# A four-layer kernel on one core: the first attention's query pieces kept dense, its preparation joined with its loop

**Profile.** How to read it: one execution, slowest core, us unless ns; L and a number is a source line. 1 busy time by engine, 2 the same in 40 slices (tenths; PEclk the granted TensorE clock), 3 DMA queues, 4 the chain that set the end, 5 groups by cost and what they waited for, 6 DMA issues and landing times. The chain is left out here.

```text
span 3542.1 us, 64209 instructions
## 1 busy us (share of the span) xinstructions
PE 2912.3 (82%) x18753; PEld 1523.6 (43%) x18753; DVE 2040.3 (58%) x4206; ACT 1411.9 (40%) x3023; POOL 652.5 (18%) x487
## 2 busy tenths in 40 slices
PE   4699999999999998998657757699999979766775
PEld 2244444444444444443323323366666546333332
DVE  7467677767767676774546546244444420546644
ACT  3155555555555555555121111244444432121121
POOL 6211222221222221220312212000000000312321
PEclk8699999999999999999878878799999989878887
DMA  7434433433443433430100000111111100100000
GB/s 208 114 104 120 120 111 115 113 92 110 120 120 106 120 101 94 120 102 16 58 0 0 0 0 0 51 32 31 31 31 31 25 27 0 55 0 0 0 0 21
DMA packets 114573, 221.46 MB, mean 63 GB/s; under 512 B 12545, under 2 KB 78830, under 8 KB 113902
## 3 DMA queue, kind: packets, MB, share of 16 engines
q1 hardware_dynamic: 114286, 217.58, 22.0%
HBM read 167.11 MB, written 50.09 MB: 61 GB/s over the span
## 5 line engine op out<-in xcount | busy, mean ns | idle before, releaser
L589 DVE CUSTOM_DVE_ANT_0 masked<-ps_a,mask 112x750 f32<-112x750 f32 x1024 | 941.8, 936 | 396.8 <-PE ps_a L476 383.6
L549 ACT ACTIVATE probs<-ps_a 128x448 f32<-128x448 f32 (+1 forms) x1536 | 742.6, 542 | 549.7 <-PE ps_a L442 546.4
L476 PE MATMUL ps_a<-ks,q_row 96*112 96x375 bf16 x2048 | 530.3, 342 | 56.5 <-DVE part_max L589 33.1
L442 PE MATMUL ps_a<-q_sc,ks 99*128 99x448 bf16 (+1 forms) x1536 | 453.2, 360 | 50.6 <-ACT probs L549 30.3
L462 PE MATMUL ps_a<-probs,vp 128*32 128x224 f32 x6144 | 378.1, 364 | 1.3 <-ACT probs L549 0.9
L476 PEld LDWEIGHTS ps_a<-ks,q_row 96*112 96x112 bf16 x2048 | 221.9, 133 | 325.3 <-issue 263.7
L1858 DVE CUSTOM_DVE_ANT_0 f_masked<-ps_c,f_mp 112x432 f32<-112x432 f32 x256 | 145.5, 605 | 222.7 <-PE ps_c L1710 220.3
L442 PEld LDWEIGHTS ps_a<-q_sc,ks 99*128 99x128 bf16 (+1 forms) x1536 | 132.8, 100 | 282.2 <-issue 232.3
L226 POOL CAST k_piece<-kv_t 64x1500 bf16<-64x1500 f32 x32 | 45.7, 1428 | 1056.4 <-ACT kv_t L218 1056.4
L205 PE MATMUL ps_a<-ctx_t,wkv 128*128 128x375 f32 x512 | 197.0, 510 | 42.1 <-PEq L266 24.9
L462 PEld LDWEIGHTS ps_a<-probs,vp 128*32 128x32 f32 x6144 | 163.0, 110 | 159.1 <-issue 58.3
(11 more groups left out here) (287 smaller groups left out, 3984.2 us busy)
## 6 DMA issues: line engine op xcount, KB each, us to landing
ctx_t<-in_ctx_t SPq DMA_DIRECT2D x32, 1500.0 KB, 10.3
ks<-k_scr SPq DMA_DIRECT2D x64, 562.5 KB, 5.1
mask<-in_mask SPq DMA_DIRECT2D x64, 328.1 KB, 5.8
k_scr<-k_piece SPq DMA_DIRECT2D x32, 562.5 KB, 8.3
k_scr<-k_piece SPq DMA_DIRECT2D x32, 375.0 KB, 8.3
f_context<-in_ctx_t SPq DMA_DIRECT2D x32, 375.0 KB, 3.2
q_row<-q_scr SPq DMA_DIRECT2D x32, 336.0 KB, 5.7
q_sc<-q_scr SPq DMA_DIRECT2D x32, 336.0 KB, 6.5
```

Source lines behind the costliest of these rows:

```text
L442: mm = pe.matmul(out, ks[par][:, j, at], q_sc[par][:, j], start=True, stop=not with_mask)
L476: mm = pe.matmul(ps[0:2 * L, bank + i, 0:SC], q_row[which][:, j, h, gp * 2 * L:(gp + 1) * 2 * L], ks[which][0:SROWS, j, at], start=True, s ...
L549: act.activation(probs[t % 2][0:n, i], ps[0:n, k % SCORE_BANKS, 0:PW] .rearrange("p (h n) -> p h n", h=2), ACT.Exp).then_inc(probs_done, 1)
L589: dve.tensor_tensor_reduce(out=masked[:, u % 2], in0=two_banks(bank, 2 * L), in1=in_two(mask[which][:, c * SU:(c + 1) * SU]), scale=1.0, s ...
```

**Timings so far.**

| | us |
|---|---|
| median of 3 runs (3537.30 to 3543.28) | 3539.97 |
| the profiled execution | 3543.89 |
| its span | 3542.1 |
| PE busy | 2912.3 (82%) |
| DVE busy | 2040.3 (58%) |
| ACT busy | 1411.9 (40%) |
| POOL busy | 652.5 (18%) |
| mean granted clock of TensorE | 0.912 |

**Computes.**

```python
q = hidden_state @ Wq + bq
k = encoder_hidden_state @ Wk + bk
v = encoder_hidden_state @ Wv + bv
q = q.reshape(b, l, KVH, GROUPS, HD).transpose(0, 2, 3, 1, 4)
k = k.reshape(b, s, KVH, HD).transpose(0, 2, 1, 3)
v = v.reshape(b, s, KVH, HD).transpose(0, 2, 1, 3)
scores = jnp.einsum('bkgld,bksd->bkgls', q, k) * scale
scores = scores + encoder_attention_mask[:, :, None, :, :]
attn = jax.nn.softmax(scores, axis=-1)
out = jnp.einsum('bkgls,bksd->bkgld', attn, v)
```

**Modification.**

**Queries are kept dense.** `qp` holds the three pieces without zero columns, 64 partitions x 3 x 896, in two buffers of their own. ACT's, DVE's and POOL's steps become one instruction of 64 partitions each. `qr` has one buffer. `q_scr` and `k_scr` are laid out with the half of the key heads outermost. A store covers all the slots of one piece for one half (the source repeated by a broadcast), so a chunk takes 6 stores of 32 partitions, and K takes 6 instead of 3. A query tile is loaded by two DMAs of 48 partitions, each into its own columns (runs of 448 bytes); the other columns of `q_row` and `q_sc` are zeroed once, by POOL, which also sets the ones of `ks`. The order of the slots changes; the six pairs are the same.

**One block.** The preparation's code runs at the head of each engine's code of the loop. Ahead of body -2 PE waits for the last bias additions, K's reads, the presets, the zeros and `x_bias`. SP stores K and chunk 0, waits for these, runs its body -2 (the first loads of batch 0), and then stores chunks 1 to 7. DVE adds to `x_nat` behind the last chunk.

```diff
-K_PIECES = (0, 0, 0, 1, 1, 2)
-Q_PIECES = (0, 1, 2, 0, 1, 0)
+K_PIECES = (0, 0, 0, 1, 2, 1)
+Q_PIECES = (2, 1, 0, 0, 0, 1)
...
-    q_scr = nc.dram_tensor("q_scr", [NS, KVH * HD, B, 2, QW], BF16).ap()
-    k_scr = nc.dram_tensor("k_scr", [2, NS, KVH * HD, S], BF16).ap()
+    q_scr = nc.dram_tensor("q_scr", [2, NS, KVH * HD // 2, B, QW], BF16).ap()
+    k_scr = nc.dram_tensor("k_scr", [2, 2, NS, KVH * HD // 2, S], BF16).ap()
...
             for r in range(3):
-                slots = [s for s in range(NS) if K_PIECES[s] == r]
-                sp.dma_start(k_scr[par, slots[0]:slots[-1] + 1].rearrange("s d x -> d s x"),
-                             k_piece[:, r:r + 1].to_broadcast([KVH * HD, len(slots), S])).then_inc(k_out, 16)
+                at, count = slots_of(K_PIECES, r)
+                for h, on in HEADS:
+                    sp.dma_start(k_scr[par, h, at].rearrange("s d x -> d s x"),
+                                 k_piece[on, r:r + 1].to_broadcast([KVH * HD // 2, count, S])).then_inc(k_out, 16)
...
-            sp.dma_start(to, q_view[bass.ds(b, 1)].rearrange("o p j h n -> p (o j) h n")).then_inc(which, 16)
+            for h in range(2):
+                sp.dma_start(to[h * SROWS // 2:(h + 1) * SROWS // 2, :, h],
+                             q_view[h, bass.ds(b, 1)].rearrange("o p j n -> p (o j) n")).then_inc(which, 16)
...
+        qr = sb("qr", [KVH * HD, CH, QW])
+        qp = [sb(f"qp{i}", [KVH * HD, 3, CH * QW], BF16) for i in range(2)]
...
+        def store_q(sp, c):
+
+            sp.wait_ge(q_lo, c + 1)
+            for r in range(3):
+                at, count = slots_of(Q_PIECES, r)
+                for h, on in HEADS:
+                    sp.dma_start(q_scr[h, at, :, c * CH:(c + 1) * CH].rearrange("s d b n -> d s (b n)"),
+                                 qp[c % 2][on, r:r + 1].to_broadcast([KVH * HD // 2, count, CH * QW]))\
+                      .then_inc(q_out[c % 2], 16)
...
+            store_k(sp, 0)
+            store_q(sp, 0)
+            sp.wait_ge(q_out[0], 16 * Q_STORES)
+            sp.wait_ge(zeroed, ZEROS)
+
+        def early_pool(pool):
+
+            zeros = [(tile[:], 0.0) for tile in q_row + q_sc] + [(tile[SROWS:MROWS], 1.0) for tile in ks]
+            for n, (where, value) in enumerate(zeros):
+                pool.memset(where, value).then_inc(zeroed, 1)
+                pool.wait_ge(zeroed, n + 1)
+            split_k(pool, 0, kv_t[0][0:KVH * HD])
+            for c in range(CHUNKS):
+                pool.wait_ge(q_mid, c + 1)
+                pool.tensor_tensor(qp[c % 2][:, 2], flat(qr[:]), qp[c % 2][:, 1], ALU.subtract).then_inc(q_lo, 1)
...
+                dve.wait_ge(q_hi, c + 1)
+                if c >= 1:
+                    dve.wait_ge(q_lo, c)
+                dve.tensor_tensor(flat(qr[:]), flat(q32[c % 2][:]), qp[c % 2][:, 0], ALU.subtract).then_inc(q_r1, 1)
...
+            for c in range(CHUNKS):
+                act.wait_ge(q_add, G * (c + 1))
+                if c >= 2:
+                    act.wait_ge(q_out[c % 2], 16 * Q_STORES * (c // 2))
+                act.activation(qp[c % 2][:, 0], flat(q32[c % 2][:]), ACT.Copy).then_inc(q_hi, 1)
+                act.wait_ge(q_r1, c + 1)
+                act.activation(qp[c % 2][:, 1], flat(qr[:]), ACT.Copy).then_inc(q_mid, 1)
...
             @block.sync
             def _(sp):
-                all_bodies(sp, sp_body)
+                early_sp(sp)
+                sp_body(sp, -2, 0)
+                for c in range(1, CHUNKS):
+                    store_q(sp, c)
+                for i in range(2):
+                    sp.wait_ge(q_out[i], 16 * Q_STORES * len(range(i, CHUNKS, 2)))
+                all_bodies(sp, sp_body, -1)
```

More of the change, by code:

```diff
@@ L77, with slots_of @@
 FRONT_UNITS = front_order()
+def slots_of(pieces, r):
+    slots = [i for i in range(NS) if pieces[i] == r]
+    step = slots[1] - slots[0] if len(slots) > 1 else 1
+    return slice(slots[0], slots[-1] + 1, step), len(slots)
 def natural(b):
@@ L236, in layer0 @@
         CW = CH * L
[L237 to L349, removed]
-                    def round_q_middle(c):
-                        act.wait_ge(q_r1, 2 * (c + 1))
-                        for h, on in HEADS:
-                            act.activation(qp[c % 3][on, 1, :, h], qr[c % 2][on], ACT.Copy).then_inc(q_mid, 1)
-                    act.wait_ge(kv_loaded, 32)
-                    for c in range(NKV):
-                        kv_evacuate(act, 0, c, kv_t[0], FIRST_KV[c])
-                    act.wait_ge(zeroed, len(qp))
-                    for c in range(CHUNKS):
-                        act.wait_ge(q_add, G * (c + 1))
-                        if c >= 3:
-                            act.wait_ge(q_out[c % 3], 16 * NS * (c // 3))
-                        for h, on in HEADS:
-                            act.activation(qp[c % 3][on, 0, :, h], q32[c % 2][on], ACT.Copy).then_inc(q_hi, 1)
-                        round_q_middle(c)
@@ new lines, in early_dve @@
+        def early_dve(dve):
+            sets = [(ones[:], 1.0)]
+            for i in range(2):
+                sets += [(vp[i][:], 0.0), (vp[i][:, :, :, HD:HD + 1], 1.0)]
+            for n, (where, value) in enumerate(sets):
+                dve.memset(where, value).then_inc(preset, 1)
+                dve.wait_ge(preset, n + 1)
+            dve.wait_ge(loaded, 48)
+            for c in range(CHUNKS):
+                for g in range(G):
+                    dve.wait_ge(q_mm, G * c + g + 1)
+                    if c >= 2:
+                        dve.wait_ge(q_hi, c - 1)
+                        dve.wait_ge(q_r1, c - 1)
+                    dve.tensor_scalar(q32[c % 2][:, :, g * L:(g + 1) * L],
+                                      ps[0:KVH * HD, Q_BANKS[g], 0:CW].rearrange("p (b l) -> p b l", l=L),
+                                      bq[:, g:g + 1], float(HD) ** -0.5, ALU.add, ALU.mult).then_inc(q_add, 1)
+                dve.wait_ge(q_hi, c + 1)
+                if c >= 1:
+                    dve.wait_ge(q_lo, c)
+                dve.tensor_tensor(flat(qr[:]), flat(q32[c % 2][:]), qp[c % 2][:, 0], ALU.subtract).then_inc(q_r1, 1)
+            dve.wait_ge(late_loaded, 16 * LATE_LOADS)
+            dve.tensor_copy(identb[:], ident[:]).then_inc(x_bias, 1)
+            dve.tensor_tensor(x_nat[:], x_nat[:], bo[:].unsqueeze(1).to_broadcast([P, PAIRS, E]),
+                              ALU.add).then_inc(x_bias, 1)
+            dve.wait_ge(x_bias, 2)
@@ L658, in pool_body, with all_bodies @@
                 split_k(pool, b + 3, kv_t[nx][0:KVH * HD])
-        def all_bodies(eng, body):
-            for b in range(-2, 1):
+        def all_bodies(eng, body, first=-2):
+            for b in range(first, 1):
                 body(eng, b, b % 2)
@@ L677, in _ @@
             def _(pe):
+                early_pe(pe)
                 all_bodies(pe, pe_body)
```

65 lines of the change are left out of this document (59 added, 6 removed).

**Forecast.** PE was taken to bound the loop and the preparation to hold PE before it; from the profiled 3543.9 us, -19.1 (preparation) and -6.9 (loop) gave 3517.9, so 3514 for the median, range 3498 to 3531.

**Effect.** Faster: a run takes 0.95% less time than it did.

| | before | after |
|---|---|---|
| median (range), 6 runs each, us | 3538.64 (3535.68 to 3543.28) | 3507.32 (3501.42 to 3512.02) |
| ratio after to before, 95% interval | | 0.9905 (0.9894 to 0.9916) |
| the profiled execution, us | 3543.89 | 3511.76 |
| its span, us | 3542.1 | 3510.0 |
| mean granted clock | 0.912 | 0.915 |

The changed kernel is faster by about 1%: 31.3 us between the medians, 32.1 between the profiled spans. The forecast was 3514, its range 3498 to 3531.

A forecast was written before the change was run, and what follows sets the result against it.

The forecast's parts named there:

- The bound: Whole kernel: PE bounds the loop and waits for the preparation before it; preparation and PE's waits inside the loop can pay.
- the filling: From PE's start on batch 1's K and V to the first score: length left unchanged at 68.7 us.
- step 3: Preparation's start: K split begins at 18.2 us; SyncE's added wait for chunk 0's stores puts chunk 3's rounding at 48.
- step 2: Preparation's two qp buffers: round trip to the stores' landing is 12.8 us, setting the pace at 6.4 a chunk.
- step 1: Preparation's chunks: 64-partition instructions halve each pair's cost, but one qr makes subtractions wait, 5.4 us a chunk.
- step 4: Preparation's end: PE starts behind the addition to x_nat, at 81 us instead of 100.35, -19.1 us; filling overlaps last stores.
- The loop: Loop over batches: query tiles of half the bytes let ctx_t begin 0.87 us earlier, -6.9 us (bounds 0 and -14.6).
- the stall: PE's wait for the ctx_t load in the loop, 0.70 us in one batch, 6.9 in all, expected to go.
- rival E: Loop's query loads: 448-byte packets cost more than 896-byte ones, PE waits longer for ctx_t, 3571 us; chance 0.08.
- B: Loop gains nothing, as ctx_t is held by its own 1500 KB or the 0.7 us of issue: 3521 us; chance 0.20.
- C: Preparation's stores are no faster, pace 7.7 us a chunk, PE starts near 88: 3524 us; chance 0.10.
- D: Nothing measurable: first score held by something taken as covered, such as a late half of K: 3537 us; chance 0.04.

The follow-up runs named there:

- experiment 8: Changed kernel with three staging buffers, chunk 1's stores ahead of batch 0's loads, and no PE wait for the addition to x_nat: 3495.30 us, ratio 0.9870.
- experiment 3: Changed kernel without PE's wait for the addition to x_nat: 3501.81 us, ratio 0.9884.
- experiment 1: Changed kernel with dense pieces kept, but the preparation again its own block with a barrier ahead of body -2: 3511.83 us, ratio 0.9910.
- experiment 5: Changed kernel with chunk 1's stores ahead of SP's wait for chunk 0's landing and of batch 0's first loads: 3507.43 us, ratio 0.9897.
- experiment 6: Changed kernel with three staging buffers for the pieces instead of two: 3504.78 us, ratio 0.9897.
- experiment 2: Changed kernel with each query load issued twice, the second copy into a spare tile that nothing reads: 3512.86 us, ratio 0.9920.
- six K stores (4): Kernel before the change, with K stored by six DMAs of 32 partitions instead of three of 64: 3541.25 us, ratio 0.9997.
- experiment 7: Changed kernel with three staging buffers and two qr buffers instead of one: 3501.63 us, ratio 0.9885.

**Why the prediction was right, and where its terms were off.**

**The bound.** Right: the preparation gave 25.8 of 32.1 us, the loop's part 8.1, and the filling between them kept its length, 68.7 and 68.5 us. In the other runs with the dense pieces it was between 66.9 (experiment 8) and 70.7 (experiment 3).

**The start (step 3).** Right almost to the row: the split of K was to begin at 18.2 and began at 17.80 (behind the last memset, 7.35 + 10.25), chunk 0's GpSimd part was to end at 30.2 and ended at 29.8 (27.91 + 1.87), chunk 3's rounding was to start at 48 and started at 48.36. The added wait of SP did what the step said; experiments 1 and 5 show it by taking it away (42.02 and 42.07). That it came out so close was luck in part: chunk 1's stores were given 6.4 us from first issue to landing and took 7.2 beside batch 0's loads (issued from 41.13, awaited until 48.36), while the same term was too large everywhere later.

**The round trip (step 2).** The mechanism was right, as experiment 6 shows; the size was off. It was to be 12.8 us and is 9.7. From 48.36 to 67.76 are two round trips, 19.4 us instead of 25.6, and these 6.2 us are nearly all of the miss at PE's start (74.55 instead of 81.1). Both halves of the term were too large. From the first rounding to GpSimd's end, 6.4 were expected and 5.0 measured (51.49 + 1.87 - 48.36): VectorE's subtraction took 1.08 us where half of the earlier trace rows is 1.89, and GpSimd's 1.87 where I took 2.36. From there to the next rounding, 6.4 were expected and 4.7 measured. The stores after (ns of issue min/median/max, then us to landing):

```profile
L273 SPq DMA_DIRECT2D q_scr<-qp x48: 327/442/1304, 33.2 to 78.5; - x48
...
DMA to landing us min/median/max: 2.0/2.6/4.6
```

An issue took 0.442 instead of 0.61 us, and the landing 2.6 instead of 3.3: 5 x 0.44 + 2.6 = 4.8. PE's start fell outside the bounds of the term (-13 to -23), since these varied only issue and landing and left out that the halved durations in the earlier trace rows were those of two engines running side by side. With one `qr` their subtractions no longer do, which was said in step 1 as a cost and not seen as a gain.

**The end (step 4).** Right in its order: the subtraction, the addition to x_nat, PE 10.76 us idle until it ends, GpSimd's last part stretched to 5.15 us, the row product at 106.64 without a wait for K. Wrong in its last conclusion, that the gain is PE's beginning to fill beside the last stores. Experiment 1 has the barrier and loses 0.85 us at PE's start: the 6.9 us that PE stands at it are what the overlap saves, and the hold of step 3 takes them back. The prediction counted that hold, but not that a kernel with the barrier would be without it.

**The loop.** The sum was near (-8.1 against -6.9), the account of it right only in part. The stall went. PE's waits for the context after, from 130 to 1560 us, all that is left:

```profile
PEld ps_a L218 <- DMA ctx_t<-in_ctx_t: 1.3, 6, 0.3
```

PE has no row for the context any more, where the earlier trace rows have 6.9 and 14.6. The cause given was the smaller packets, and the DMA queue after, from 340.4 to 340.8 us, bears that out:

```profile
DMA packets 219, 0.11 MB, mean 270 GB/s; under 512 B 214, under 2 KB 214, under 8 KB 219
...
q1 hardware_dynamic: 219, 0.11, 126.7%
```

16 x 0.4 us x 1.267 / 219 = 37 ns a packet of 448 bytes (whole packets are counted, hence more than 100%), against 72 ns for 896; 36 was the estimate. So rival E is out. The Trainium skill's "DMA: Bandwidth & Descriptors", Specifications, wants 512 bytes for line rate; that does not show in these loads, whose cost stays in proportion to their bytes. No run changes the bytes alone, though: experiment 2 brings two more issues along, and the order of the slots was not tested by itself.

But the stall was not worth its 6.9 us. The context's issues tell where the 8.1 came from, before and after; the first two are 24 bodies apart, the third is four further on, and the last score stands behind them:

```profile
171.74 0.61 SPq L402 DMA_DIRECT2D ctx_t<-in_ctx_t  x1
...
1320.81 0.40 SPq L402 DMA_DIRECT2D ctx_t<-in_ctx_t  x1
...
1515.30 0.61 SPq L402 DMA_DIRECT2D ctx_t<-in_ctx_t  x1
...
1672.87 0.58 PE L442 MATMUL ps_a<-q_sc,ks 99*92 99x448 bf16 x2
```

```profile
146.57 0.59 SPq L402 DMA_DIRECT2D ctx_t<-in_ctx_t  x1
...
1294.14 0.40 SPq L402 DMA_DIRECT2D ctx_t<-in_ctx_t  x1
...
1482.89 0.59 SPq L402 DMA_DIRECT2D ctx_t<-in_ctx_t  x1
...
1638.75 0.58 PE L442 MATMUL ps_a<-q_sc,ks 99*92 99x448 bf16 x2
```

The 24 bodies take 1149.1 and 1147.6 us, a gain of 1.5 (in the seven runs that load dense pieces once they take 1145.5 to 1147.7), though PE's wait for the context in them fell from 4.6 us to nothing. With the loads doubled they take 1150.5. The four bodies behind them, each from one issue of the context to the next, with PE's wait for the context in brackets:

| body | before | six K stores (4) | after | loads doubled (2) |
|---|---|---|---|---|
| first | 47.33 [0.7] | 47.35 [0.8] | 46.57 [0] | 46.59 [0] |
| second | 53.95 [0] | 52.51 [0] | 51.49 [0] | 49.93 [0] |
| third | 47.09 [0.5] | 47.01 [0.6] | 45.31 [0] | 46.83 [0.7] |
| fourth | 46.12 [0.3] | 46.06 [0.3] | 45.38 [0] | 45.16 [0] |

The third body's rows in the waits view, before and with the loads doubled:

```profile
PE ps_a L205 <- DMA ctx_t<-in_ctx_t: 0.5, 1, 0.5
```

```profile
PE ps_a L221 <- DMA ctx_t<-in_ctx_t: 0.7, 1, 0.7
```

The first, third and fourth gain 3.3 us together, and there the time goes with PE's wait for the context: with the loads doubled it is back in the third, and so is most of the third's time, while the other two have neither. So the stall was worth some 3.5 to 5 us of its 6.9: 3.5 by experiment 2, from the first to the last score, 4.8 by these bodies (1.5 + 3.3).

The rest is not the stall's. The second of the four is the first body behind the loop proper, whose code is its own, and every run has one long wait of VectorE there. In the windows view, before and after:

```profile
1368.14:1422.09 53.95, 47.03 (x351) 23.24 (x350) 33.55 (x77) 27.10 (x60) 9.04 (x5) 0.91 0.34 98
```

```profile
1340.71:1392.20 51.49, 46.03 (x350) 22.27 (x349) 33.58 (x77) 27.19 (x60) 8.92 (x6) 0.93 0.33 97
```

VectorE waits there for "issue", 5.1 us before and 4.1 after, and PE behind it 4.8 and 3.3; the granted clock of that body is 0.91 and 0.93, of its neighbours 1.00. This body gives 2.5 of the 8.1 us, and the stretch from the last issue to the last score 1.7; from the first score to the first of these issues 0.9 is lost. Why VectorE's wait is shorter stays open. It is 3.0 to 5.3 us in the ten profiles, 5.3 in experiment 1 with its dense pieces, and the two kernels with the old pieces differ by 1.4 in this body, so these 2.5 us are not shown to be the change's. That the loop's sum came near the forecast is luck in part: the stall gave less than its 6.9, and what made up for it was in no term.

**The rivals.** B (nothing from the loop) falls by the 8.1 us; by the stall alone, 3.5 to 5 us, the loop lies between B and the forecast. C falls by the stores' landing, D by the row product at 106.64, E by the 37 ns. The forecast's 3514 was 6.7 us above the median. In the profile, where its sum was 3517.9 and 3511.8 was measured, the miss is 6.1: 6.7 at PE's start (25.8 for 19.1), nearly all of it the round trip, 0.2 in the filling and 1.2 in the loop, less the 2.0 of the rest.

**What to carry to other kernels.**

A duration read where two engines run side by side should not be halved and kept when the change sets them apart; look for a row where the engine ran alone, and let the bounds take both. Where a ring of buffers sets the pace, write the round trip down as a sum of its parts and add a buffer before you move a barrier: here the third buffer was worth 6.4 us at PE's start, one block in place of the barrier 0.85, and 4.9 once chunk 1's stores stood ahead of batch 0's loads. The total of a wait is not what its removal gives: 4.6 us of waiting in 24 bodies gave 1.5, and 0.5 in one later body 1.8. Read it body by body, and in more than one run.

**What the runs showed of the hardware that was not expected.**

- VectorE's subtraction of 896 f32 elements took 1.08 us alone and 1.43 when it started beside GpSimd's (experiment 7), and it then ended 0.94 us after GpSimd's end; in the changed kernel chunk 0's took 2.35 beside GpSimd's split of K and ended 0.95 after that one's end (23.46 and 22.51). GpSimd's, 1.87 alone, took 5.15 beside VectorE's addition to x_nat, and ended 1.74 after its end (76.03 and 74.29). So in these pairs the later one took about as long after the other's end as it takes alone, as if it had waited for it.
- The first four K and V products took 2.84 us behind an idle 10.76 us of PE, and 1.53 behind an idle of 2.45 or 0.54 (experiments 3 and 8); the granted clock of these stretches was 0.50 and 1.00, the two levels of 1.2 and 2.4 GHz. The filling as a whole gained little by it: in experiment 8 it had a granted clock of 0.69, PE busy 46.8 us and 66.9 us in all, in the changed kernel 0.62, 51.2 and 68.5.
- One wait of 5 us of VectorE between bodies that run at a granted clock of 1.00 went with more than its own length: the body with it took 53.95 us against 47.09 for the next.
